# Last feed-forward network of a four-layer decoder: which engine takes the rounding constant off the quantised inner values

**Trace summary.** How to read it: one execution, slowest core, us unless ns; L and a number is a source line. 1 busy time by engine, 2 the same in 40 slices (tenths; PEclk the granted TensorE clock), 3 DMA queues, 4 the chain that set the end, 5 groups by cost and what they waited for, 6 DMA issues and landing times.

```text
span 2004.6 us, 34311 instructions
## 1 busy us (share of the span) xinstructions
PE 1633.3 (81%) x12457; PEld 1169.0 (58%) x12460; DVE 1369.6 (68%) x3107; ACT 1096.5 (55%) x2272; POOL 698.4 (35%) x773
## 2 busy tenths in 40 slices
PE   6588870828999788879898899988989987888864
PEld 5344440717888555657777667765559965555532
DVE  2567752147777799559999667759954456478876
ACT  4488850206677477448788245546754440147642
POOL 1344426177888212236566402220000110001138
PEclk9699975969999999977787999999999998979985
DMA  2200001100000000010000100000000000000000
GB/s 90 102 12 11 6 32 42 54 21 17 1 1 1 1 2 1 4 38 1 1 1 1 58 2 2 2 11 2 2 1 1 1 17 1 17 1 1 2 1 21
DMA packets 10422, 29.26 MB, mean 15 GB/s; under 512 B 2113, under 2 KB 6663, under 8 KB 9361
## 3 DMA queue, kind: packets, MB, share of 16 engines
q1 hardware_dynamic: 8210, 24.98, 3.5%
q0 software_dynamic: 2048, 2.12, 0.4%
HBM read 23.92 MB, written 5.24 MB: 15 GB/s over the span
## 4 chain that ended last, share of the span: by engine, by line
PE 42%; DVE 20%; POOL 13%; issue 8%; ACT 4%; DMA 0%; POOLq 0%; DVEq 0%; ACTq 0%
PE PS L1121 5%; PE PS L1203 4%; DVE negmax L2398 4%; PE PS L1263 3%; POOL big L742 3%; PE PS L1473 3%; PE PS L1484 3%; POOL big L730 3%; DVE V L2909 2%; POOL big L738 2%; PE PS L1277 2%; PE PS L1719 2%; PE PS L1285 2%; DVE QS L2458 1%; PE PS L1178 1%
## 5 line engine op out<-in xcount | busy, mean ns | idle before, releaser
L1919 ACT ACTIVATE big<-PS 128x1024 f32<-128x1024 f32 (+1 forms) x256 | 248.2, 971 | 136.1 <-PE PS L1214 135.7
L2398 DVE TENSOR_REDUCE negmax<-PS 128x4 f32<-128x1024 f32 x192 | 234.5, 1222 | 42.3 <-PE PS L1203 40.7
L634 POOL TENSOR_TENSOR rstd<-veps,mhalf 128x2 f32<-128x2 f32 x80 | 57.6, 720 | 396.1 <-DVE veps L2276 394.9
L1203 PE MATMUL PS<-KS,QS 32*128 32x256 f32 (+1 forms) x1152 | 134.3, 319 | 47.6 <-DVE negmax L2398 41.2
L1203 PEld LDWEIGHTS PS<-KS,QS 32*128 32x128 f32 x1152 | 86.2, 188 | 124.0 <-DVE negmax L2398 90.1
L1263 PE MATMUL PS<-big,V 128*32 128x256 f32 (+1 forms) x2048 | 134.5, 381 | 0.0
L1214 PE MATMUL PS<-QS,KS 32*128 32x256 f32 (+1 forms) x1152 | 133.2, 318 | 1.4 <-ACT big L1919 1.4
L1975 ACT ACTIVATE KS<-PS,NB,W 128x256 fp32r<-128x256 f32 x160 | 81.6, 561 | 77.4 <-PE PS L1121 48.5
L660 POOL TENSOR_TENSOR res<-resb,XB 128x256 f32<-128x256 f32 x24 | 17.4, 727 | 300.7 <-ACT resb L1989 300.7
L1975 ACT ACTIVATE QS<-PS,NB,W 128x256 fp32r<-128x256 f32 x160 | 81.6, 561 | 41.4 <-PE PS L1121 41.4
L1121 PE MATMUL PS<-xT,W 128*128 128x256 f32 x320 | 89.5, 404 | 14.1 <-ACT xT L1958 11.3
(11 more groups left out here) (420 smaller groups left out, 4550.7 us busy)
## 6 DMA issues: line engine op xcount, KB each, us to landing
W<-in_wpack SPq DMA_DIRECT2D x1, 4180.0 KB, 13.6
W<-in_wpack SPq DMA_DIRECT2D x1, 2836.5 KB, 9.2
W<-in_wpack SPq DMA_DIRECT2D x1, 2560.0 KB, 8.4
W<-in_wpack SPq DMA_DIRECT2D x3, 772.0 KB, 4.9
mask_i<-in_mask SPq DMA_DIRECT2D x8, 256.0 KB, 2.7
W<-in_wpack SPq DMA_DIRECT2D x1, 1798.0 KB, 6.6
x_tok<-in_x SPq DMA_DIRECT2D x1, 1024.0 KB, 4.9
ctxT<-in_ctx SPq DMA_DIRECT2D x1, 1024.0 KB, 7.4
```

The source lines that it names most:

```text
L1203: mm = nc.tensor.matmul(PS[:, MAXB[half], o], QS[r, bm % 2, tm, j * P:(j + 1) * P], KS[r, bm % 2, tm, k], start=not a.causal, stop=last)
L1919: nc.scalar.activation(PX[:, T % 2, 2 * p:2 * p + 2, 0:cols], PS[:, exp_banks(g)[0]:exp_banks(g)[0] + 2, 0:cols], ACT.Exp, scale=a.scale). ...
L2398: ins = nc.vector.tensor_reduce(negmax[:, h:h + 2, :].rearrange("p h j -> p (h j)"), banks.rearrange("p h (j k) -> p (h j) k", j=2), AX.X, ...
```

**Timings so far.**

| what | us |
|---|---|
| median of 3 runs | 2003.01 (2002.23 to 2004.89) |
| the profiled execution: its own time, its span | 2006.41, 2004.6 |
| GpSimd's subtract (L855), mean of the 16 | 1.943 |
| GpSimd's root (L634), its mean in the last 105 us | 0.723 |
| GpSimd's normalisation (L862), mean of one half | 0.876 and 0.923 |
| VectorE in this stage: gated (L3120), row maximum (L3127), times inverse plus MAGIC (L3135), mean of one | 0.746, 1.220, 0.492 |
| ScalarE in this stage: silu (L2220), copy_n (L2213), copy_h (L2226), mean of one | 0.686, 0.366, 0.589 |

**Reference program.**

```python
def _L3_ffn_ref(x, w_gate, w_up, w_down):        # HIDDEN = 128, INNER = 512; x is 8 x 256 x 128
    def _weight_quant(w):
        scale = 1.0 / jnp.clip(jnp.mean(jnp.abs(w)), 1e-05)
        wq = jnp.clip(jnp.round(w * scale), -1.0, 1.0) / scale
        return w + jax.lax.stop_gradient(wq - w)
    def _act_quant(x):
        scale = 127.0 / jnp.clip(jnp.max(jnp.abs(x), axis=-1, keepdims=True), 1e-05)
        xq = jnp.clip(jnp.round(x * scale), -128.0, 127.0) / scale
        return x + jax.lax.stop_gradient(xq - x)
    def _bitlinear(x, w):
        return jnp.einsum('bsi,oi->bso', _act_quant(x), _weight_quant(w))
    gate = jax.nn.silu(_bitlinear(x, w_gate))
    up = _bitlinear(x, w_up)
    return _bitlinear(gate * up, w_down)
...
x = _layernorm(x + _L3_ffn_ref(x, L3_ffn_w_gate, L3_ffn_w_up, L3_ffn_w_down), axis=-1)
```

**Patch.** ScalarE does the subtraction, with an activation Identity whose bias is a column of -MAGIC; the `min` with 127 falls away. It does so after the silu of the next batch, ahead of `copy_n` and `copy_h`. GpSimd keeps root and normalisation. VectorE fills the new column in the stage before.

```diff
+        minus_magic = sb("minus_magic", [P, 1])
...
             def L3f():                      # GpSimd
                 n = "L3f"
 
-                def subtract(b):
-                    for j in range(2):
-                        pool.wait_ge(sem(f"{n}_gq"), 2 * b + j + 1)
-                        if b >= 2:
-                            pool.wait_ge(sem(f"{n}_mT_psum"), b - 1)
-                        nc.gpsimd.tensor_scalar(h_quantised(b, j), h_of(KT, b, j), MAGIC, 127.0, ALU.subtract, ALU.min)\
-                          .then_inc(sem(f"{n}_hq"), 1)
...
-                for b in range(B):
-                    subtract(b)
-                    if b:
-                        normalise(b - 1)
+                for b in range(B - 1):
+                    normalise(b)
                 inverse_root(n, B - 1)
...
+                def subtract(b):            # ScalarE
+                    for j in range(2):
+                        act.wait_ge(sem(f"{n}_gq"), 2 * b + j + 1)
+                        if b >= 2:
+                            act.wait_ge(sem(f"{n}_mT_psum"), b - 1)
+                        nc.scalar.activation(h_quantised(b, j), h_of(KT, b, j), ACT.Identity, bias=minus_magic[:, :])\
+                          .then_inc(sem(f"{n}_hq"), 1)
+
                 copy_n(0)
                 for b in range(B):
                     silu(b)
+                    if b:
+                        subtract(b - 1)
                     if b + 1 < B:
                         copy_n(b + 1)
                     if b:
                         copy_h(b - 1)
+                subtract(B - 1)
                 copy_h(B - 1)
...
             def L3f_weight_means():         # VectorE, in the stage before
+                line.did(nc.vector.memset(minus_magic[:, :], -MAGIC))
```

**Predicted.** The prediction took GpSimd's chain, 6.74 us a batch, to bound the last stage, and a 6.65 us ring through ScalarE and TensorE after it. Gains of 0.4 + 2.8 + 3.2, about 6.4 us, gave 1996.8 us, range 1994.2 to 2000.0.

**Effect.** Run time stayed within half a per cent, down by 0.41%.

| | before | after |
|---|---|---|
| median of 6 runs, us | 2003.22 (2002.21 to 2004.89) | 1995.11 (1993.58 to 1997.10) |
| ratio, 95% interval | | 0.9959 (0.9949 to 0.9969) |
| the profiled execution: its time, its span | 2006.41, 2004.6 | 1996.05, 1994.3 |
| GpSimd busy over the span | 698.4 | 663.5 |
| ScalarE busy over the span | 1096.5 | 1104.9 |

The kernel became faster by 8.1 us, 0.4%. The spans of the two profiled executions differ by 10.3 us, which is more: in the one of before the last stage began at 1936.09 (the first ScalarE copy of the stage), in the one of after at 1933.96, though nothing of weight was changed ahead of it. This start moves by some us between executions of nearly the same code: it lay between 1928.95 and 1936.09 in the six profiles of this study.

What follows compares the result with a forecast made beforehand.

Steps and rivals of the forecast that it cites:

- GpSimd's chain bounds the stage: Last stage before the change: waits run through GpSimd alone, 6.74 us per batch, of which the change takes 3.93 away.
- a new ring through ScalarE and TensorE closes, 6.65 us long: Middle of the last stage: silu, subtract, transposes, copy_h, narrow, widen and next silu would set the period, 6.65 us.
- four terms: Parts of the 6.65 us: widen to second silu's end 2.64, two subtractions 1.35, to the copy 0.7, to next widen 1.95.
- The start: Batch 1 of the last stage: ScalarE would end the subtractions near 1950.4 where GpSimd ended at 1953.16, gaining 2.8 us.
- The middle: Overlapped batches of the last stage: hardly faster, 0.1 us for each of four periods, 0.4 us together.
- The end: Last batch: subtractions end 7.2 us after the last widen, not 10.8; 3.6 less 0.4 waiting for batch 6's normalisation, 3.2.
- The sum: Whole span: 0.4 in the middle, 2.8 at the start and 3.2 at the end, about 6.4 us gained.
- The rival: ScalarE in the last stage: Identity and silu share no table, two 1.28 us loads per batch, about 2017 us; held unlikely.

**Why the prediction was right, and which term of it was off.**

**The main cause.** In the kernel before, the last stage was paced by GpSimd: per batch two subtractions (3.93 us), a root (0.73) and a normalisation (1.8), with the short gaps between them 6.75 us, and the subtraction was slow because of its form. With the subtraction left on GpSimd, but as `add` and `mult` instead of `subtract` and `min`, one instruction took 0.697 us instead of 1.943, and the kernel took 1993.6 us instead of 2002.8 (the kernel before, median of 16 runs made beside it). With the change, on ScalarE, one took 0.711 us and the kernel 1995.1. So what was gained is a subtraction of 0.7 us in place of 1.9 on the path of the stage; leaving GpSimd is one way to it and was not necessary for it. With the `min` alone dropped, still on GpSimd, one took 1.605 us and the kernel 1998.0: that is 4.8 us gained by leaving out the `min`, which came along with the move. The prediction took 3.93 us a batch as the price of GpSimd and did not ask whether it was the price of the instruction; its sum did not depend on that.

**The step "GpSimd's chain bounds the stage"** was right. The chain of waits after the change has no subtraction of GpSimd in it, and the stage went from 63.61 to 55.44 us.

**The step "a new ring through ScalarE and TensorE closes, 6.65 us long"** was right in kind. The ring goes from a subtraction through the transposes, the copy, `narrow` and `widen` to the silu, behind which the next subtraction stands in ScalarE's queue. It was 6.51 us long at the granted clock of 0.50, the level of the kernel before. Three of its four terms came as added up (2.64, 0.71 and 1.95 us); the pair of subtractions, put at 1.35, ended 1.21 us after the second silu, since a pair took 1.32 us and its record began 0.11 before the silu's ended. With each ScalarE subtraction done twice the period became 7.74 us and the kernel took 2002.7: this ring has no slack.

**The start, predicted to gain 2.8 us**, counted to the end of the second batch's subtraction, gained 3.06. Of this 0.29 came from VectorE, which delivered the values 12.12 us after the start of the stage where it had taken 12.41: its conversion ahead of them took 0.43 us beside an idle GpSimd and 0.73 beside a busy one.

**The middle, four periods of 0.1 us, together 0.4, is the term that was mis-sized**: it gained 1.81 us. Two things lay under it. First, the ring was 0.24 us shorter than GpSimd's period and not 0.1, so the four periods gained 0.95. Second, in the profiled execution TensorE was granted 2.4 GHz for part of two of the four periods (a mean granted clock of 0.77 and 0.78 in their stretches), which took 6.31 and 5.86 us; against 6.51 each this is the other 0.86. That part was luck. With only the last batch's subtraction put back on GpSimd, the batches before it do the same work, and there the clock stayed at 0.50 and no period was shorter than 6.51. What lifted the clock is not shown: TensorE had worked without a gap for 2.96 us (1943.28 to 1946.24) before it rose, and for 2.95 us at the same place (1942.00 to 1944.95) in the execution where it did not rise.

**The end, predicted at 3.6 us less 0.4 for a wait on the normalisation of the batch before the last, so 3.2**, gained 3.30. The last subtraction ended 7.09 us after the start of the last `widen` where it had ended 10.83 after it (7.2 and 10.8 in the prediction), and the wait was 0.46 us, where it was forecast. With the last batch's subtraction alone put back on GpSimd, the stretch from the start of the last `widen` to the end of the stage took 15.99 us, against 13.59 after and 16.89 before.

**The sum, 6.4 us of the span**: the stage gained 8.17 and the medians 8.1 (against the 16 other runs of the kernel before, 7.7). The predicted 1996.8 us was 1.7 too high. In the two profiles the middle gained 1.41 more than predicted, of which 0.86 is the clock; whether the clock rose in the runs behind the median is not known.

**The rival, a table load of 1.28 us at each change between silu and Identity**, did not happen. ScalarE's subtractions took 0.711 us, and the stage has one load only, ahead of its first silu. This agrees with the Trainium skill, "ScalarE: Activation LUTs", section "Table sets: the hidden batching unit", which says that cheap functions such as identity are in every set. The same page, section "What ACT_TABLE_LOAD costs", puts 2.66 us on a switch of sets, 1283 ns for the load and about 1380 ns for a drain. The load here took 1.28 us (1934.35), and the silu began 0.02 us after its end (1935.65), so no time for a drain shows here.

**What to carry to other kernels.**

Before work is moved away from a slow engine, compare the instruction with others of that engine per element. The profile before had GpSimd's `min` and `max` on 128x1024 (L696) at 1041 ns beside this `subtract` and `min` on 128x512 (L855) at 1943 ns, and another form of the instruction was worth as much as the move:

```profile
L696 POOL TENSOR_SCALAR KT<-QT 128x1024 f32<-128x1024 f32 x64 | 66.6, 1041 | 90.6 <-DVE QT L2417 71.8 <-ACT big L1941 17.5
...
L855 POOL TENSOR_SCALAR On<-KT 128x512 bf16<-128x512 f32 x16 | 31.1, 1943 | 6.4 <-DVE KT L3135 5.2
```

When one engine's chain is relieved, add up the ring that closes behind it, with queue order taken in. Here 3.93 us a batch left GpSimd, and the period fell by 0.24 only; 6.36 of the 8.17 us came from the first two batches and the last, where little overlaps. Of the two ways to the short subtraction, the one that stays off the ring (on GpSimd, with VectorE as the limit, 5.65 us a batch) had the shorter stage, 54.43 us, than the one that lies in it (on ScalarE, 6.51 us a batch), 55.44. Whether the whole kernel is shorter too, 1993.6 against 1995.1 us, the runs do not settle.

**What the runs showed of the hardware that was not expected.**

GpSimd's time for a `tensor_scalar` on 128x512, f32 to bf16, depends on which operations it does: `subtract`, `min` 1943 ns; `subtract` alone 1605 ns; `add`, `mult` 697 ns. The Trainium skill, "GPSIMD Engine Reference", section "4.1 Engine selection", says of one-input operations that they run at roughly line rate. Per column these are 1.4 ns for `add`, `mult`, but 3.8 and 3.1 for the other two, so whether that holds depends here on the form.

Some of VectorE's instructions took longer beside a busy GpSimd. The conversion to bf16 of the last four tiles (128x512), with no wait in it, took 0.73 us in the kernel before, where GpSimd was subtracting, and 0.43 us after, where GpSimd was idle:

```profile
1944.64 0.73 DVE L3111 TENSOR_SCALAR one_more<-big 128x512 bf16<-128x512 f32 x1
```

```profile
1942.51 0.43 DVE L3114 TENSOR_SCALAR one_more<-big 128x512 bf16<-128x512 f32 x1
```

The first fence is of the timeline before, the second of after. With the `min` dropped (GpSimd busy at that time) it took 0.72 us, with `add` and `mult` (GpSimd idle at that time) 0.43. This fits the Trainium skill, "SBUF — State Buffer", section "Who interferes with whom": VectorE and GpSimd share a pair of ports, and VectorE's `tensor_scalar` in a two-port mode can be held up on it. The section speaks of a full block for the whole instruction of the other; the loss measured here was 0.30 us beside a GpSimd instruction of 1.94, and that decides. For the change it is worth 0.3 us at the start of the stage. In the kernel with the `min` alone dropped it came to 0.46 us of each period: two of VectorE's instructions on two columns, `veps` (the variance plus its constant) and one on the row factors `rt`, took 0.49 and 0.31 us where 0.17 each is the undisturbed time. Not every such instruction is slowed: in the kernel before one `veps` took 0.17 us (1957.75) in the middle of a pair on GpSimd. GpSimd was slowed as well: before, its two normalisations took 1.80 to 1.84 us where VectorE wrote the rounded values beside them, and 1.57 after, where it did not. These are coincidences in time, seen in the traces; no run changed the ports' use alone.
